# A routed product-key transformer block on one core: the users of one PSUM bank re-placed, one per step, and read first in the next step

## What was changed

The tables of steps are rewritten so that no two users of `psM` stand in one step of the 32. Four of these users (`kT`, `turn`, `x1T`, `item`) now stand behind the table product on TensorE, in the step's last place; the first three stood at the step's front. ScalarE reads `kT`, `turn` and `x1T` out at the front of its next step, where it read them within the same step; the values' product of a head stands three steps behind its scores instead of four, and is read one step later as before. On VectorE the read of the output product (`Y2`) moves ahead of the reciprocals, the selection and the row maxima of its step. The router's pieces and the row sums (`SUM_AT`) move by one or two steps in places, and the first step of all is one earlier.

```diff
-PROB, TURNED, RECIP, MIXED, SCALED = 1, 2, 3, 4, 5
-KT_AT = {0: 9, GROUP: 13, 1: 19, GROUP + 1: 22, 2: 26, GROUP + 2: 29, 3: 33, GROUP + 3: 37}
-TURN_AT = [-2, 6, 14, 20]
+PROB, TURNED, RECIP = 1, 2, 3
+KT_AT = {0: 8, GROUP: 14, 1: 18, GROUP + 1: 20, 2: 25, GROUP + 2: 28, 3: 31, GROUP + 3: 36}
+MIX_AT = {0: 13, OWN: -48, GROUP: 19, 1: 23, GROUP + 1: 26, 2: 30, GROUP + 2: 33, 3: 37, GROUP + 3: 41}
+TURN_AT = [-3, 3, 11, 17]
-SUM_AT = [7, 17, 24, 31]
-TOKENS, PROJ, Y1, NORM1, X1T, SIMS, QUERIES, BACK, STORE, Y2, NORM2 = -61, -55, -46, -44, -41, -38, 7, 43, 47, 48, 52
-KEYS0, PAIRS0, ROWS0 = (-37, -36, -35, -34), (-32, -31, -30, -29), (-23, -22, -21, -20)
-KEYS1, PAIRS1 = (-28, -27, -26, -24), (-19, -18, -17, -16)
-CODES0, CODES1 = (-14, -13, -12, -11), (-10, -9, -7, -6)
+SUM_AT = [7, 16, 23, 29]
+TOKENS, PROJ, Y1, NORM1, X1T, SIMS, QUERIES, BACK, STORE, Y2, NORM2 = -62, -58, -47, -44, -42, -38, 7, 42, 44, 45, 52
+KEYS0, PAIRS0, ROWS0 = (-37, -36, -34, -33), (-32, -31, -30, -29), (-23, -22, -21, -20)
+KEYS1, PAIRS1 = (-28, -27, -26, -24), (-19, -18, -17, -15)
+CODES0, CODES1 = (-14, -13, -12, -11), (-10, -8, -7, -6)
+MIX = {SPAN * t + at: (t, h) for t in range(TILES) for h, at in MIX_AT.items()}
...
             for i in range(FIRST, LAST):
+                if i % 2 == 0:
+                    key_products(i // 2)
+
+                if i in ITEM:
+                    ... scores
+                if i - TURNED in ITEM:
+                    ... turn_probabilities
+                ... sims
+                table_product(i - 2 * LAG)
+
                 if i in KEYS:
                     t, h = KEYS[i]
                     pe.wait_ge(m_read, M_USE["kT", t, h])
...
                     pe.transpose(psM[:, 0:P], x1[:, t % 3].rearrange("p a d -> p (a d)"), ident[:]).then_inc(m_full, 1)
-
-                if i % 2 == 0:
-                    key_products(i // 2)
-                ... scores, turn_probabilities, sims, table_product
-
-                if i - MIXED in ITEM:
-                    t, h = ITEM[i - MIXED]
+                if i in MIX:
+                    t, h = MIX[i]
...
-                item = ITEM.get(i - SCALED)
+                item = MIX.get(i - 1)
...
-                if i in KEYS:
-                    t, h = KEYS[i]
+                if i - 1 in KEYS:
+                    t, h = KEYS[i - 1]
...
-                turn = part_at(i, TURN_AT)
+                turn = part_at(i - 1, TURN_AT)
...
-                t = tile_at(i, X1T)
+                t = tile_at(i, X1T + 1)
...
+                t = tile_at(i, Y2)
+                if t is not None:
+                    dve.wait_ge(y2_free, t + 1)
+                    dve.wait_ge(m_full, M_USE["wo", t] + 1)
+                    nc.vector.tensor_tensor(y2[:], psM[:, 0:D], x1[:, t % 3, 0, :], ALU.add).then_inc(m_read, 1)
+                    dve.wait_ge(m_read, M_USE["wo", t] + 1)
                 if i - RECIP in ITEM:
...
-                t = tile_at(i, Y2)
-                if t is not None:
-                    ...
+                if tile_at(i, Y2) is not None:
                     moments(1, y2)
```

More of the change, by code:

```diff
@@ L93, in uses @@
     for i in range(FIRST, LAST):
+        if i in ITEM:
+            use(s, "scores", *ITEM[i])
+        if i - TURNED in ITEM:
+            use(s, "pT", *ITEM[i - TURNED])
+        if tile_at(i, SIMS) is not None:
+            use(s, "sims", tile_at(i, SIMS))
         if i in KEYS:
@@ L99, in uses @@
             use(m, "x1T", tile_at(i, X1T))
[L100 to L105, removed]
-        if i - MIXED in ITEM:
-            use(m, "item", *ITEM[i - MIXED])
+        if i in MIX:
+            use(m, "item", *MIX[i])
         for name, offset in (("queries", QUERIES), ("oT", BACK), ("wo", STORE), ("tokens", TOKENS), ("proj", PROJ)):
@@ L424, in _ @@
             for i in range(FIRST, LAST):
-                if i in KEYS:
-                    t, h = KEYS[i]
[L427 to L433, removed]
-                turn = part_at(i, TURN_AT)
[L435 to L442, removed]
-                t = tile_at(i, X1T)
-                if t is not None:
-                    pe.wait_ge(x1_ready, t + 1)
-                    pe.wait_ge(m_read, M_USE["x1T", t])
-                    pe.transpose(psM[:, 0:P], x1[:, t % 3].rearrange("p a d -> p (a d)"), ident[:]).then_inc(m_full, 1)
                 if i % 2 == 0:
@@ L476, in _ @@
                 table_product(i - 2 * LAG)
-                if i - MIXED in ITEM:
-                    t, h = ITEM[i - MIXED]
+                if i in KEYS:
+                    t, h = KEYS[i]
+                    pe.wait_ge(m_read, M_USE["kT", t, h])
+                    if h < GROUP:
+                        pe.wait_ge(kv_summed, GROUP * t + h + 1)
+                        pe.transpose(psM[0:D, 0:P], kvn[0][:, 0:D], ident[:]).then_inc(m_full, 1)
+                    else:
+                        pe.wait_ge(kv_evicted, GROUP * t + h - GROUP + 1)
+                        pe.transpose(psM[:, 0:P], kvn[1][:], ident[:]).then_inc(m_full, 1)
+                turn = part_at(i, TURN_AT)
+                if turn:
+                    t, k = turn
+                    pe.wait_ge(split_ready, t + 1)
+                    pe.wait_ge(m_read, M_USE["turn", t, k])
+                    for n in range(NBLK):
+                        last = pe.transpose(psMb[:, n * P:(n + 1) * P], spl[:, t % 2, k, n].rearrange("p a s l -> p (a s l)"),
+                                            identb[:])
+                    last.then_inc(m_full, 1)
+                t = tile_at(i, X1T)
+                if t is not None:
+                    pe.wait_ge(x1_ready, t + 1)
+                    pe.wait_ge(m_read, M_USE["x1T", t])
+                    pe.transpose(psM[:, 0:P], x1[:, t % 3].rearrange("p a d -> p (a d)"), ident[:]).then_inc(m_full, 1)
+                if i in MIX:
+                    t, h = MIX[i]
                     pe.wait_ge(s_read, S_USE["pT", t, h] + 1)
```

## The computation

```python
h = tok(x, W)                                   # overlapping patches, real FFT, one matrix
h = layernorm(h + attn(h, Wq, bq, Wk, bk, Wv, bv))      # one head, causal
# the memory layer, 8 heads of 64, per head 64*64 = 4096 rows:
q = (x @ Wq).reshape(b, n, HEADS, DIM) * DIM ** (-0.5)
kv_scores, indices = _pk(x, Wq_pk, pk_keys)     # top 16 of the sums of two top-16 lists, softmax
k = jnp.einsum('bnhk,bnhkd->bnhd', kv_scores, keys_table[ind])
v = jnp.einsum('bnhk,bnhkd->bnhd', kv_scores, values_table[ind])
attn = softmax(where(causal, einsum('bihd,bjhd->bhij', q, k), neg))
out = einsum('bhij,bjhd->bihd', attn, v).reshape(b, n, HEADS * DIM) @ Wo
h = layernorm(h + out)
```

## The kernel as it stood

| what | value |
|---|---|
| time, median of 3 | 3227.43 us (3219.33 to 3235.43) |
| the profiled execution: its time, its span | 3244.55 us, 3242.7 us |
| TensorE (PE) busy | 2838.6 us, 88% |
| VectorE (DVE) busy | 2514.3 us, 78% |
| ScalarE (ACT) busy | 2233.3 us, 69% |
| GpSimd (POOL) busy | 2168.3 us, 67% |
| mean granted TensorE clock | 0.946 |
| chain that ended last | PE 50%, DVE 21%, ACT 15%, issue 8%, POOL 5% |

### Profiler output for the unedited kernel

The page is one execution under the profiler, slowest core; times in us unless marked ns, Lnnn a source line. Parts: engine busy times, 40 slices in busy tenths (PEclk is TensorE's granted clock), DMA queues, the critical chain, the costliest instruction groups (busy, mean ns, idle before and its releaser), DMA issues.

```text
span 3242.7 us, 61960 instructions
## 1 busy us (share of the span) xinstructions
PE 2838.6 (88%) x20048; PEld 2051.8 (63%) x20304; DVE 2514.3 (78%) x9865; ACT 2233.3 (69%) x5187; POOL 2168.3 (67%) x2053
## 2 busy tenths in 40 slices
PE   5488898999988988999998889989998888899998
PEld 5355666666666666666666566666666665666666
DVE  3988887787888788777687887888877888888733
ACT  1377766677767776767666777777777777777664
POOL 0577776676667777766566777776766777776661
PEclk9699999999999999999999999999999999999888
DMA  4111111111111111111111111111111111111110
GB/s 148 42 54 57 54 44 50 47 55 51 40 49 56 53 56 51 53 39 49 48 49 48 50 54 51 54 56 49 52 41 48 57 55 55 54 44 44 41 44 15
DMA packets 80116, 166.54 MB, mean 51 GB/s; under 512 B 41713, under 2 KB 42162, under 8 KB 79282
## 3 DMA queue, kind: packets, MB, share of 16 engines
q0 software_dynamic: 65536, 134.35, 14.5%
q1 hardware_dynamic: 14258, 28.22, 2.8%
HBM read 161.38 MB, written 1.05 MB: 50 GB/s over the span
## 4 chain that ended last, share of the span: by engine, by line
PE 50%; DVE 21%; ACT 15%; issue 8%; POOL 5%; DMA 1%; DVEq 0%; SPq 0%; ACTq 0%
PE psW L407 14%; PE psS L326 8%; PE psM L337 6%; PE psR L348 5%; POOL G L311 5%; ACT ew L536 5%; DVE G L703 4%; PE psR L354 4%; ACT G L554 3%; DVE big L847 3%; PE psR L369 2%; DVE ew L693 2%; ACT pT L629 2%; PE psS L331 1%; PE psM L510 1%
## 5 line engine op out<-in xcount | busy, mean ns | idle before, releaser
L311 POOL DMA_INDIRECT G<-table,idx x2048 | 2164.6, 1057 | 1016.9 <-issue 624.3
L407 PE MATMUL psW<-tab,ew 128*128 128x128 f32 x8192 | 1139.3, 285 | 0.0
L407 PEld LDWEIGHTS psW<-tab,ew 128*128 128x128 f32 x8192 | 1031.1, 198 | 54.2 <-issue 54.2
L554 ACT ACTIVATE G<-G,wgt 128x128 f32<-128x128 f32 x2048 | 652.7, 396 | 30.6 <-DMA G<-table,idx 28.9
L536 ACT ACTIVATE ew<-psR 128x1024 f32<-128x1024 f32 x512 | 495.8, 1021 | 146.8 <-PE psR L355 130.2
L693 DVE SCALAR_TENSOR_TENSOR ew<-psR,ew 128x1024 f32<-128x1024 f32 x256 | 313.5, 1225 | 277.0 <-PE psR L355 193.1
L914 DVE TENSOR_REDUCE col<-psS 128x1 f32<-128x256 f32 (+7 forms) x288 | 216.9, 753 | 256.3 <-PE psS L327 254.5
L545 ACT ACTIVATE over<-psR,shift 128x1024 bf16<-128x1024 f32 x256 | 285.4, 1115 | 101.0 <-PE psR L355 83.7
L326 PE MATMUL psS<-kT,qT 64*128 64x512 f32 (+3 forms) x768 | 313.7, 517 | 39.2 <-ACT pT L629 30.8
L348 PE MATMUL psR<-turned,sel 64*128 64x512 bf16 x1024 | 325.4, 397 | 15.7 <-DVE ew L693 13.9
L354 PE MATMUL psR<-turned,sel 64*128 64x512 bf16 x1024 | 328.1, 402 | 0.2
(11 more groups left out here) (133 smaller groups left out, 3936.4 us busy)
## 6 DMA issues: line engine op xcount, KB each, us to landing
G<-table,idx POOLq DMA_INDIRECT x2048
xin<-x SPq DMA_DIRECT2D x32, 512.0 KB
tab<-dense SPq DMA_DIRECT2D x4, 2048.0 KB, 10.7
out<-y SPq DMA_DIRECT2D x32, 32.0 KB
tab<-w_tok SPq DMA_DIRECT2D x4, 144.0 KB
iota<-iota_d SPq DMA_DIRECT2D x1, 256.0 KB
iota<-iota_d SPq DMA_DIRECT2D x1, 224.0 KB
kT<-w_pk SPq DMA_DIRECT2D x1, 128.0 KB
```

The lines of the kernel that those rows point to most:

```text
L311: pool.indirect_dma_start(G[:, h % 2, k, :], None, table, bass.IndirectOffsetOnAxis(idx[:, t % 2, h, k:k + 1], 0),).then_inc(gathered[h], 16)
L407: last = pe.matmul(psW[:, 0:KV], ew[beta // 2 % EW][:, beta % 2, q * P:(q + 1) * P], tab[k][:, c, :], start=(c == 0), stop=(c == CHUNKS - 1))
L554: last = nc.scalar.mul(G[:, h % 2, k, :], G[:, h % 2, k, :], wgt[:, t % 2, h, k:k + 1])
```

## Expected

TensorE was taken to bound the kernel, busy for 88% of the span. Waits of 138 us go and about 40 us come back, net about 100 us: 3227 - 100 = 3125 us, range 3045 to 3205.

## Timing with the edit

Run time went up by 8.3%.

| | before | after |
|---|---|---|
| time, median of 6 | 3231.76 us (3219.33 to 3268.16) | 3502.16 us (3496.58 to 3509.05) |
| span of the profiled execution | 3242.7 us | 3501.7 us |
| mean granted TensorE clock | 0.946 | 0.884 |
| falls of the clock, past the first 145 us | 44 | 67 |
| time at the half clock, past the first 145 us | 290 us | 740 us |

The kernel became slower: ratio 1.0829, 95% interval 1.0778 to 1.088 (it compares the mean times of fast runs; one run of the kernel before, 3268.16 us, counts as slow and is left out). The last two rows of the table are counted in the trace's clock records, which hold two levels only, full (2.4 GHz) and half (1.2 GHz); the mean clock says the same over the whole span: 2 x (1 - 0.946) x 3242.7 = 350 us at half clock before, 2 x (1 - 0.884) x 3501.7 = 812 us after.

What follows compares the result with a forecast made beforehand.

Steps and rivals of the forecast that it cites:

- TensorE sets the pace, and the change can only move waits: Whole kernel: TensorE busy for 88% of the span, arithmetic unchanged, so only waits within its 404 us idle can move.
- With the users behind the table product, TensorE has a step's other products to do before it needs the bank: Front of steps: 94 of the selection transposes' 124.7 us and 13 of the token transpose's 15.7 us of waiting go.
- The row sums stand at nearly the same distance as before: Key transposes waiting for VectorE's row sum: only half of their 62.3 us goes, 31 us.
- The scores will wait longer for the probabilities: Scores, nearer the front of their step: their 57.9 us wait for transposed probabilities grows by about 40 us.
- The way to end slower: ScalarE's 416 moved readings wait 350 us, not 112; half the added 238 us delays exponentials: 3346 us. Slower: chance 0.10.
- three waits: TensorE at step fronts: selection transposes 124.7 us, key transposes 62.3, token transpose 15.7; 138 of 203 us should go.

Runs made afterwards that it cites:

- the first repair: Changed kernel with head 3's row sum back at step 31 (from 29) and its key transpose at step 32: 3405.73 us.
- the second: Changed kernel with head 3's values' product in step 38 instead of 37, tokens and projections earlier: 3411.03 us.
- both repairs: Changed kernel with head 3's row sum and key transpose later, values' product a step later, tokens and projections earlier: 3218.86 us; timed again, 0.9904 of the kernel before.

## Review

### Why the prediction was wrong

**The main cause.** The kernel is 8.3% slower because TensorE's clock is at half for 812 us of the span instead of 350. TensorE was busy in 695 of these 812 us, and in 288 of the 350. The same table product took 2.02 us at half clock and 1.06 us at full clock, so the 407 us more of work at half clock cost about 204 us, by this estimate, of the 259 us by which the profiled execution is longer. The rest is idle time. Two waits in each tile, TensorE for ScalarE's reading of the keys, bring the clock down. The proof that the clock, more than the waiting, costs the time is a kernel in which TensorE was given 48 products with zeros in place of idling through one of these waits. The product behind the wait came no sooner, 4.79 us after the start of the table product ahead of it in both, and TensorE did more; its clock stayed up there, and the kernel took 3309.31 us instead of 3502.16 us. That was one run, on a chip on which the kernel before took 3287.05 us.

**TensorE sets the pace, and the change can only move waits.** TensorE does set the pace, but the sum treated the length of its work as fixed. This is the first step that failed: the term of the clock is missing. Past the first 145 us, TensorE had 14 idle gaps of over 3 us before and 50 after, 30 of them at step 5 of a tile and 20 at step 26. At 13 of the 14 and at all 50 the clock fell, within the gap or at most 1.5 us behind it. The falls also became longer, 6.6 us on average before and 11.0 us after. At step 5 the half clock lasted over values' product, key products, scores, projections and queries, up to 20.5 us; behind that place it came to 447 us in all (each fall counted to the longest gap in the 8 us ahead of it), where the kernel before had 184 us behind its wait there. Total idle time hardly tells this: it was 404 us before and 443 us after, but many short waits became fewer, longer ones. The Trainium skill's page "TensorE: Matmul & The Clock Gate", section "HAM oscillation — how this bites in real kernels", describes a loop in which TensorE waits each time round and begins each next round at the low clock; the trace agrees, with 0.50 granted in the stretch behind the wait and 1.00 in the same stretch with the wait filled.

**With the users behind the table product, TensorE has a step's other products to do before it needs the bank.** This step of the prediction failed at step 5. In an odd step with no scores and no transposes of probabilities a step's work is one table product, 1.06 us. The key transpose of head 7 at step 4 and the values' product of head 3 at step 5 are such neighbours: between them TensorE had the 1.06 us only. ScalarE, which reads the keys first in step 5, comes there only after exponentials, probabilities, weighting and expansion of the steps before. The values' product waited 3.5 us on average, 108.8 us in 31 tiles. The old order had a wait for the same reading, about 2.7 us (83.6 us in 31 tiles), before the selection transposes; the trace shows the copy of the selection codes (0.56 us), which the new table puts ahead of it on ScalarE, as one reason for the longer wait, and this was not tried alone.

**The row sums stand at nearly the same distance as before.** For the key transposes that wait on VectorE's sums they do: their wait for the sums fell from 62.3 to 4.1 us, more than forecast. But ScalarE weights the gathered rows over the four steps ahead of a sum, and the sum of head 3 moved from step 31 to 29. In 22 tiles, among them the four of every eight with the shortest attention, the rows were not there yet, ScalarE stood for them (143.5 us against 28.9), and TensorE behind it for 109 us at step 26, followed by 201 us at half clock. Here TensorE had 3.0 us of other products between the two users of the bank, and they were not enough. With this sum put back two steps (and its key transpose one step later) ScalarE's wait fell to 22.6 us, no fall of the clock was left at step 26, and the kernel took 3405.73 us.

**The scores will wait longer for the probabilities.** They did not: 40.3 us against 57.9.

**The way to end slower.** The prediction saw a slower ending, at 3346 us, by readings that wait as the values' readings do. That mechanism did not occur: the moved readings of the gathered keys and of the selection wait 8.5 and 66.6 us, 75 us together, where they waited 112 us before and were to wait 350 us with those of the tokens. The readings of the values' product wait 264.0 us instead of 216.2. The harm came the other way round, TensorE waiting for a late reading.

**What was right.** One user per step, last in it and read first in the next, does take the waits away that the prediction named: of the 203 us of its three waits 58 are left, 145 us less where 138 were forecast. With the sum of head 3 back and the values' product of head 3 a step later, the rest of the change ran in 0.9904 (0.9866 to 0.9943) of the time before, a gain of 1% where 3% was forecast. By single runs, not timed beside the changed kernel, the first repair alone was worth 96 us, the second 91 us and both together 283 us. The half clock adds up in the same way, 79 us less, 187 us less and 423 us less; why the two together do more than their sum stays open. Also open is what sets how long the clock stays down once it has fallen: behind waits of the same 3.24 us at step 5 it stayed down for 6.8 us in one tile and for 13.7 us in another.

### What to carry to other kernels

When a schedule is moved about on an engine whose clock falls behind waits, look at how long single waits become and where they stand, and not only at the sum of waits: 218 us of waits in two places came with a loss through the clock (about 204 us) that is larger than all that the waits taken away were worth (145 us). Short waits are not safe either: with both repairs, 19 waits of at most 2.2 us at step 5 were still followed by 205 us at half clock. When two users of one buffer are put a step apart, count what the waiting engine has to do in just that step, and what stands ahead of the reading in the reader's program at that step. When a consumer is moved earlier, follow its inputs back through every engine, here sum, weighting, gather.

### What the runs showed of the hardware

- Filling a wait with products that add zeros made a kernel faster: 2.84 us of them in the place shown, the same 48 products in each tile, 193 us gained in one run (3309.31 against 3502.16 us).
- The half clock lasted far longer than the wait that preceded it, up to 20.5 us after a wait of 3.7 to 3.8 us, though TensorE was busy without a break (11.90 of 11.90 us in the stretch shown above at 0.51).
- The time of one and the same kernel goes with the granted clock: in 13 runs on one chip the kernel before had spans from 3239.2 us at 0.945 to 3288.2 us at 0.930.
